# Prologue of a two-layer graph network: adjacency turned ahead of x, four late loads on another queue, two groups of POOL's additions in the other order

**Trace summary.** How to read it: one execution, slowest core, us unless ns; L and a number is a source line. 1 busy time by engine, 2 the same in 40 slices (tenths; PEclk the granted TensorE clock), 3 DMA queues, 4 the chain that set the end, 5 groups by cost and what they waited for, 6 DMA issues and landing times.

```text
span 1783.2 us, 22557 instructions
## 1 busy us (share of the span) xinstructions
PE 1629.1 (91%) x7658; PEld 591.3 (33%) x7658; DVE 1581.0 (89%) x2134; ACT 1100.7 (62%) x1351; POOL 1504.4 (84%) x719
## 2 busy tenths in 40 slices
PE   3799599999999999999999999999999999998873
PEld 3587133333333333333333333333333332222210
DVE  2756799999999999999999999999999999888864
ACT  2101167767777777677677777777676766655654
POOL 1603199999999999999999999999999999887774
PEclk9999899999999999999999999999999999999986
DMA  6004101111111111111111111111111112222211
GB/s 169 1 8 119 40 31 43 37 44 48 49 37 37 56 42 43 43 43 37 49 48 44 37 37 49 49 42 43 43 37 37 55 36 72 68 79 70 61 49 48
DMA packets 87367, 88.13 MB, mean 49 GB/s; under 512 B 58610, under 2 KB 61234, under 8 KB 87252
## 3 DMA queue, kind: packets, MB, share of 16 engines
q1 hardware_dynamic: 83860, 84.39, 15.6%
q10 hardware_dynamic: 3072, 1.25, 0.4%
q0 software_dynamic: 320, 1.05, 0.2%
HBM read 79.44 MB, written 7.21 MB: 49 GB/s over the span
## 4 chain that ended last, share of the span: by engine, by line
PE 25%; DVE 20%; issue 15%; POOL 13%; DMA 11%; ACT 4%; SPq 1%; POOLq 0%; DVEq 0%
DVE junk L1190 13%; POOL ring L1073 10%; PE scores L825 10%; PE mixed L852 8%; DMA recip_scratch<-recip 4%; DMA recip_b<-recip_scratch 4%; DVE ring L1194 3%; POOL mixed_n L1081 3%; PE scores L832 3%; DMA max_b<-max_scratch 3%; ACT ring L967 2%; PE small L810 2%; PE extra L887 2%; DVE acted L1116 1%; ACT acted L1015 1%
## 5 line engine op out<-in xcount | busy, mean ns | idle before, releaser
L1073 POOL TENSOR_TENSOR ring<-ring,max_b 128x1024 f32<-128x1024 f32 x576 | 1349.1, 2379 | 55.9 <-DVE ring L1194 35.6
L1190 DVE CUSTOM_DVE_ANT_0 junk<-scores,graph 128x1024 bf16<-128x1024 f32 x576 | 700.7, 1216 | 56.2 <-PE scores L825 50.8
L1194 DVE SCALAR_TENSOR_TENSOR ring<-scores,graph_turned 128x1024 f32<-128x1024 f32 x576 | 702.7, 1220 | 0.0
L825 PE MATMUL scores<-x_turned,y 64*128 64x512 f32 x2304 | 627.1, 630 | 29.4 <-DVE ring L1194 28.0
L852 PE MATMUL mixed<-ring,x_rows 128*64 128x512 f32 x2304 | 553.6, 600 | 14.9 <-ACT ring L967 14.8
L962 ACT ACTIVATE ring<-ring 128x1024 f32<-128x1024 f32 x288 | 304.2, 1056 | 211.1 <-POOL ring L1073 209.1
L825 PEld LDWEIGHTS scores<-x_turned,y 64*128 64x128 f32 x2304 | 184.1, 186 | 423.8 <-issue 216.8
L970 ACT ACTIVATE ring<-ring 128x1024 f32<-128x1024 f32 x288 | 300.8, 1044 | 0.0
L967 ACT ACTIVATE ring<-ring 128x1024 f32<-128x1024 f32 x288 | 300.0, 1042 | 0.0
L852 PEld LDWEIGHTS mixed<-ring,x_rows 128*64 128x64 f32 x2304 | 161.4, 139 | 246.7 <-issue 154.6
L832 PE MATMUL scores<-mask,far 128*64 128x512 fp8e4 x1152 | 181.1, 394 | 0.0
(11 more groups left out here) (129 smaller groups left out, 902.1 us busy)
## 6 DMA issues: line engine op xcount, KB each, us to landing
max_b<-max_scratch SPq DMA_DIRECT2D x72, 512.0 KB, 3.6
recip_b<-recip_scratch SPq DMA_DIRECT2D x144, 128.0 KB, 2.8
graph<-in_adj SPq DMA_DIRECT2D x16, 512.0 KB, 4.5
y<-h_scratch SPq DMA_DIRECT2D x32, 128.0 KB, 4.4
x_scratch<-rows SPq DMA_DIRECT2D x8, 256.0 KB, 2.8
x_rows<-x_scratch SPq DMA_DIRECT2D x16, 128.0 KB, 2.4
sum_scratch<-mixed_s SPq DMA_DIRECT2D x128, 2.0 KB
h_scratch<-h_acc SPq DMA_DIRECT2D x8, 256.0 KB, 3.0
```

The costliest lines, as they stand in the source:

```text
L825: last = nc.tensor.matmul(scores[:, g % 2, half(a)], y[part(a), j % 2, t * P:(t + 1) * P], x_turned[part(a), n % 2], start=True, stop=(t % ...
L1073: nc.gpsimd.tensor_tensor(place(g), place(g), max_b[:, j % 2], ALU.subtract).then_inc(s_sub, 1)
L1190: nc.vector.tensor_tensor_reduce(out=junk[:], in0=scores[:, g % 2], in1=graph[:, t], scale=1.0, scalar=LOWEST, op0=ALU.mult, op1=ALU.max, ...
L1194: nc.vector.scalar_tensor_tensor(out=place(g), in0=scores[:, g % 2], scalar=TINY, in1=turned[:, t], op0=ALU.add, op1=ALU.mult).then_inc(s_ ...
```

**Timings so far.**

- median of 3 runs: 1785.02 us (1777.45 to 1785.55)
- profiled execution, its own time / its span: 1784.97 us / 1783.2 us
- mean granted TensorE clock: 0.974
- busy, PE / DVE / POOL / ACT: 91% / 89% / 84% / 62%
- prologue's end (VectorE's last flag): 183.75 us after the span's start

**Task.**

```python
def diffusion(x0):                       # layer 0, support0 = support1 = adj, K = 2
    x_stack = [x0]
    for support in (adj, adj):
        x1 = einsum('ij,bjk->bik', support, x0)
        x2 = 2.0 * einsum('ij,bjk->bik', support, x1) - x0
        x_stack += [x1, x2]
    return einsum('bnf,fo->bno', concatenate(x_stack, -1), weight) + bias

def gat_layer(x, graph, W, b):           # layer 1: 8 heads, then one output layer
    h = x @ W
    s = einsum('bnd,bmd->bnm', h, h) * graph
    s = where(s == 0.0, -1e16, s)
    return einsum('bnm,bmd->bnd', softmax(s, axis=2), h) + b

x = layernorm(x + diffusion(x))
heads = [gat_layer(x, adj, Wh[h], bh[h]) for h in range(8)]
out = leaky_relu(gat_layer(leaky_relu(concatenate(heads, -1)), adj, W_out, b_out))
return layernorm(x + out)
```

**Patch.** TensorE and ScalarE take all eight tiles of adj first and then the four pairs of x; the turning of w_head, its product and VectorE's two reductions of it move behind tiles 5 and 6. The loads of w_first, bias0 and the two halves of out_bias go from ScalarE's queue to the end of SyncE's first loads. POOL does the eight additions into `turned` ahead of the eight of the bias, and each of the latter waits for the mark of its tile. The first adjacency product waits for seven u parts at its start and for the eighth at its last step.

```diff
--- before.py
+++ after.py
@@ -203,6 +203,11 @@
             for b in range(B // 2):
                 sp.dma_start(x0[:, :, b * C:(b + 1) * C],
                              x[b].rearrange("(t p) c -> p t c", p=P)).then_inc(s_x[b // 2], 16)
+            sp.dma_start(w_first[:], wh[:, 0, :].rearrange("(a h) d -> a h d", a=1).broadcast_to([P, H, D])
+                         ).then_inc(s_wf, 16)
+            sp.dma_start(bias0[:], b0.rearrange("(a c) -> a c", a=1).broadcast_to([P, C])).then_inc(s_b, 16)
+            for k in range(2):
+                sp.dma_start(out_bias[k * C:(k + 1) * C], bout.rearrange("(c k) -> c k", k=1)).then_inc(s_b, 16)
 
             sp.wait_ge(s_wc, 1)
             for k in range(2):
@@ -227,25 +232,20 @@
                 act.dma_start(wk[k * C:(k + 1) * C], w0.rearrange("(k c) o -> c k o", c=C)).then_inc(s_wk, 16)
             for k in range(2):
                 act.dma_start(w_head[k * C:(k + 1) * C], wh.rearrange("h c d -> c h d")).then_inc(s_wh, 16)
-            act.dma_start(w_first[:], wh[:, 0, :].rearrange("(a h) d -> a h d", a=1).broadcast_to([P, H, D])
-                          ).then_inc(s_wf, 16)
-            act.dma_start(bias0[:], b0.rearrange("(a c) -> a c", a=1).broadcast_to([P, C])).then_inc(s_b, 16)
-            for k in range(2):
-                act.dma_start(out_bias[k * C:(k + 1) * C], bout.rearrange("(c k) -> c k", k=1)).then_inc(s_b, 16)
-
-            for b in range(NP):
-
-                for t in range(2 * b, 2 * b + 2):
-                    act.wait_ge(s_tr, t + 1)
-                    nc.scalar.activation(adj_hi[:, :, t * P:(t + 1) * P], adj_banks(t), ACT.Copy).then_inc(s_ahi, 1)
-                if b == 0:
+
+            for t in range(NT):
+                act.wait_ge(s_tr, t + 1)
+                nc.scalar.activation(adj_hi[:, :, t * P:(t + 1) * P], adj_banks(t), ACT.Copy).then_inc(s_ahi, 1)
+                if t == NT - 3:
 
                     act.wait_ge(s_wtr, 1)
                     for k in range(2):
                         nc.scalar.activation(w_t[:, :, k, :], bank[:, 4, :].rearrange("p (h c) -> p h c", h=H),
                                              ACT.Copy).then_inc(s_wtc, 1)
+                if t == NT - 2:
                     act.wait_ge(s_m, 1)
                     nc.scalar.activation(m_table[:], m_banks, ACT.Copy).then_inc(s_mhi, 1)
+            for b in range(NP):
 
                 act.wait_ge(s_xtr, b + 1)
                 nc.scalar.activation(xt(b), x_banks(b).rearrange("p t n -> p (t n)"), ACT.Copy).then_inc(s_xtc, 1)
@@ -288,18 +288,19 @@
             pool.wait_ge(s_wabs, 2)
             nc.gpsimd.tensor_tensor(w_head[:], w_head[:], w_first[:], ALU.subtract).then_inc(s_wc, 1)
 
+            for j in range(NT):
+
+                pool.wait_ge(s_alo, NT)
+                nc.gpsimd.tensor_tensor(turned[:, j], adj_hi[:, j].bitcast(F32), adj_lo[:, j].bitcast(F32),
+                                        ALU.add).then_inc(s_gt, 1)
             pool.wait_ge(s_b, 48)
             for t in range(NT):
                 pool.wait_ge(s_ud, t + 1)
+                pool.wait_ge(s_bad, NT + t + 1)
                 nc.gpsimd.tensor_tensor(x0[:, t].rearrange("p (b c) -> p b c", b=B),
                                         x0[:, t].rearrange("p (b c) -> p b c", b=B),
                                         bias0[:].rearrange("p (a c) -> p a c", a=1).broadcast_to([P, B, C]),
                                         ALU.add).then_inc(s_own, 1)
-            for j in range(NT):
-
-                pool.wait_ge(s_alo, NT)
-                nc.gpsimd.tensor_tensor(turned[:, j], adj_hi[:, j].bitcast(F32), adj_lo[:, j].bitcast(F32),
-                                        ALU.add).then_inc(s_gt, 1)
             for t in range(NT):
 
                 pool.wait_ge(s_sum, t + 1)
@@ -334,10 +335,6 @@
                                         ALU.add).then_inc(s_wbd, 1)
 
 
-            dve.wait_ge(s_wh, 32)
-            nc.vector.tensor_reduce(seen[:, 0:H], w_head[:], AX_X, ALU.max).then_inc(s_wabs, 1)
-            nc.vector.tensor_reduce(least[:, 0:H], w_head[:], AX_X, ALU.min).then_inc(s_wabs, 1)
-
             for t in range(NT):
                 dve.wait_ge(s_ahi, t + 1)
                 nc.vector.tensor_tensor(adj_lo[:, :, t * P:(t + 1) * P], adj_banks(t),
@@ -347,6 +344,10 @@
                 nc.vector.scalar_tensor_tensor(out=junk[:, 0:P], in0=graph[:, t, t * P:(t + 1) * P], scalar=1.0,
                                                in1=ident[:], op0=ALU.mult, op1=ALU.mult,
                                                accum_out=diag[:, t:t + 1]).then_inc(s_bad, 1)
+                if t == NT - 3:
+                    dve.wait_ge(s_wh, 32)
+                    nc.vector.tensor_reduce(seen[:, 0:H], w_head[:], AX_X, ALU.max).then_inc(s_wabs, 1)
+                    nc.vector.tensor_reduce(least[:, 0:H], w_head[:], AX_X, ALU.min).then_inc(s_wabs, 1)
             for b in range(NP):
                 dve.wait_ge(s_x[b], 32)
             for t in range(NT):
@@ -438,27 +439,27 @@
         @block.tensor
         def _(pe):
             pe.wait_ge(s_id, 1)
-            for b in range(NP):
-
-                for t in range(2 * b, 2 * b + 2):
-                    pe.wait_ge(s_adj[t], 16)
-                    if t >= 2:
-                        pe.wait_ge(s_alo, t - 1)
-                    for j in range(NT):
-                        last = nc.tensor.transpose(adj_banks(t)[:, j, :], graph[:, t, j * P:(j + 1) * P], ident[:])
-                    last.then_inc(s_tr, 1)
-                if b == 0:
+            for t in range(NT):
+                pe.wait_ge(s_adj[t], 16)
+                if t >= 2:
+                    pe.wait_ge(s_alo, t - 1)
+                for j in range(NT):
+                    last = nc.tensor.transpose(adj_banks(t)[:, j, :], graph[:, t, j * P:(j + 1) * P], ident[:])
+                last.then_inc(s_tr, 1)
+                if t == NT - 3:
 
                     pe.wait_ge(s_wh, 32)
                     for h in range(H):
                         last = nc.tensor.transpose(bank[:, 4, h * C:(h + 1) * C], w_head[0:C, h, :], ident[0:C, 0:C])
                     last.then_inc(s_wtr, 1)
+                if t == NT - 2:
                     pe.wait_ge(s_wtc, 2)
                     for h in range(H):
                         wt = w_t[:, h].rearrange("p k c -> p (k c)")
                         last = nc.tensor.matmul(m_banks[:, h].rearrange("p k c -> p (k c)"), wt, wt,
                                                 start=True, stop=True)
                     last.then_inc(s_m, 1)
+            for b in range(NP):
 
                 pe.wait_ge(s_x[b], 32)
                 if b == 1:
@@ -479,7 +480,7 @@
                     last = nc.tensor.matmul(bank[:, 4 * (t % 2) + b, 0:4 * C], xt(b)[:, t * P:(t + 1) * P],
                                             wbd[:, 0:2].rearrange("p k b c -> p (k b c)"), start=True, stop=True)
                 last.then_inc(s_u, 1)
-            pe.wait_ge(s_ud, NT)
+            pe.wait_ge(s_ud, NT - 1)
 
             def adj_product(t, hi, lo, fresh):
 
@@ -489,6 +490,8 @@
                         pe.wait_ge(s_vlo, NT - 1)
                     if fresh and j == NT - 1:
                         pe.wait_ge(s_vlo, NT)
+                    if t == 0 and j == NT - 1 and lo is u_lo:
+                        pe.wait_ge(s_ud, NT)
                     nc.tensor.matmul(bank[:, t % 2, :], adj_hi[:, j, cols], hi[:, j, :], start=(j == 0), stop=False)
                     if j == 0 and lo is u_lo:
```

**Predicted.** In the prologue TensorE's products set the end, each waiting in turn; the attention stage moves forward unchanged. Savings of 7 + 2 + 11.5 = 20.5 us take 1785.0 to 1764.5 us, range 1757 to 1772 us.

**Outcome.** Run time went down by 1.6%.

| | before | after |
|---|---|---|
| median | 1781.24 us (4 runs, 1770.13 to 1785.55) | 1752.73 us (4 runs, 1745.71 to 1759.06) |
| profiled execution, its own time / span | 1784.97 / 1783.2 us | 1745.71 / 1743.9 us |
| weights' product starts | 48.06 us | 35.05 us |
| first adjacency product starts | 65.94 us | 51.21 us |
| prologue's end (VectorE's last flag) | 183.75 us | 155.85 us |

The ratio is 0.984, 95% interval 0.9809 to 0.9871. The medians are 28.5 us apart and the prologue's ends 27.9 us: the gain lies in the prologue. The part behind it, which the change doesn't touch, took between 1588.0 and 1603.4 us in the eight profiles of this study, in no order that goes with the edits; the profiled execution after had a short one.

The account below looks back on a forecast made before the run.

Parts of the forecast that it names:

- first term: Prologue, wait for x: the weights' product starts at 41 us instead of 48.06 us, 7 us saved.
- The start of the weights' product: Prologue: four pairs of x at about 1.97 us follow its landing, product starts at 41 us, 7 us saved.
- Turning adj ahead of x: Prologue, TensorE: the adjacency is turned while x is under way, so only four pairs follow the landing; 7 us saved.
- The wait for seven u parts instead of eight: Before the first adjacency product: it waits for VectorE's last but one u part, not the last; 2 us saved.
- POOL's additions against the marks: Prologue: additions run from near 40 to 59 us, when the marks begin; no TensorE standstill, 11.5 us saved.
- The route to slower: Prologue: w_first lands at 61 us, additions until 83 us hold the first mark, TensorE stands some 16 us; 1788 us, 3%.
- The other fear: Prologue, u part: the additions slow VectorE's u parts, about half of the gain goes, 1775 us.

**Why the prediction was right in its mechanisms and too small in its first term.**

The change made the kernel 28.5 us faster (1781.24 to 1752.73 us, ratio 0.984, 0.9809 to 0.9871); the forecast was 20.5 us and 1764.5 us, with a range of 1757 to 1772 us that missed it. Of the 11.8 us between 1764.5 and 1752.7 us, 8.0 us is the larger gain; 3.8 us lies in the kernel before, whose median went from 1785.02 to 1781.24 us with a fourth run. The cause of the gain is in the prologue, whose end (VectorE's last flag) moved 27.9 us, from 183.75 to 155.85 us, and it has three parts. The largest is that POOL's additions into the turned adjacency no longer hold VectorE's marks while TensorE needs what follows them: undone alone, this costs 12.7 us. Turning all of adj ahead of x is worth 7.1 us, and x landing earlier 5.6 us.

- **The start of the weights' product was the step that failed.** The prediction let x land at 33.84 us as before, put four turns of 1.97 us behind it, and had the product start at 41 us, 7 us early; it named w_first as a competitor of x's loads, but gave that no price. The product started at 35.05 us, 13.0 us early. SyncE's issue of x's loads shrank from 26.77 to 17.32 us, and TensorE turned x from 29.58 us on without a wait, 4.3 us earlier. From there to the product it needed 5.5 us and not 7: the 1.97 us taken for every pair is that of the first pair behind the wait for x, and the later pairs took 1.04 us each already before the change. With w_first's load alone put back on ScalarE's queue, x's issue took 26.02 us again, TensorE waited for x until 33.70 us, and the product started at 40.82 us, 7.1 us later and close to the predicted 41; the prologue ended 5.7 us later. So that part of the change which the sum left out, moving w_first behind x, was worth 5.7 us. With the bias loads alone put back nothing was lost (prologue's end 155.22 us).

- **Turning adj ahead of x was right as a mechanism.** With only the old order of turning put back the product started at 42.16 us and the prologue ended 7.1 us later than after the change. What the old order waited for first, once the loads were moved, was w_head (13.94 us), not x. ScalarE's share had been overlooked: before the change it was issuing loads until 19.36 us and could copy no turned tile until then; with all four loads put back it was free only at 19.40 us, and adj was turned by 35.1 us, about when x would have been there. Moving w_first cures both.

- **The wait for seven u parts instead of eight came out as forecast.** Predicted 2 us; the first adjacency product waited 0.28 us instead of 2.01 us, and the stretch from the weights' product to it took 16.2 us instead of 17.9 us. This wait was not undone alone.

- **POOL's additions against the marks were right as a mechanism, and the largest single part; their start was luck.** The forecast had the additions run from about 40 to 59 us; they ran from 39.94 to 59.00 us. But it got there from an issue of x that ends at 32.35 us and some 5 us for w_first to land; the issue ended at 23.07 us, and w_first took 14.4 us to land, so that two errors of some 9 us cancel. Nor did the marks begin only at 59 us, as forecast: VectorE came to the first at 52.80 us and was held, and the standstill stayed away because TensorE still had two products to do. The forecast took 11.5 us off for the standstill of 9.12 us and the slow restart, and from the first adjacency product to the prologue's end 13.2 us went. Most of the 1.7 us more goes with the wait for the u parts: before the change, TensorE did its first product, behind the 2.01 us wait, partly at a lowered clock (granted 0.87 over 60 to 70 us; after the change 1.00), which the sum had left out: that product took 8.1 us, and 6.6 us after. With POOL's order alone put back (the bias additions first) TensorE stood for 12.32 us and the prologue ended 12.7 us later, although x's earlier landing was kept: the early start alone gives no protection. With the order kept and only the bias additions' wait for the marks taken away, the first mark lasted 17.48 us, TensorE stood for 8.98 us and the prologue ended 11.3 us later. So both halves are needed: the additions beside the weights' product, and the bias additions away from the marks.

- **The route to slower did not come, but part of it was near.** It had w_first land at 61 us, the additions end at 83 us and the time rise to 1788 us. That price does not follow from the rows: before the change the additions ended at 86.14 us, so a mark held until 83 us would have ended some 3 us earlier than then, an estimate of 1782 us. w_first did land later than before: POOL's subtraction that waits for it started at 37.62 us, against 33.03 us. The first mark was therefore held until 59.55 us, and v_lo was ready 1.65 us before TensorE's third product came to it. With the bias loads alone put back that room was gone: the additions ended 0.87 us later, the product had started 1.1 us earlier, and TensorE waited 0.26 us. The other fear, that the additions slow VectorE's u parts, did not come either: its subtractions there took their usual 0.68 to 0.69 us.

Undone one at a time the three parts cost 5.6 us (loads), 7.1 us (order of turning) and 12.7 us (POOL's order), 25.4 us of the 27.9; the rest would be the relaxed wait, 1.7 us by the rows, and what the parts share.

Run times agree with the prologue only to some us: the stage behind it took 1588.0 to 1603.4 us in eight profiles whatever the edit. What sets that spread was not tried.

**What to carry to other kernels.**

Put a load that is needed late behind the urgent ones on the same queue: 512 KB on another queue stretched the issue of x's four loads from 17.3 to 26.0 us and held the whole prologue by 5.7 us. Then look at what waits for the load that was put back: here w_first landed late enough to leave 1.65 us. When one engine's instruction grows many times its usual length, look for what runs beside it, and move that to a stretch where the first engine does work that isn't held; then look at what else the mover issues, since any of its instructions may do the same. When a prediction names a competitor that goes, price it.

**What the runs showed of the hardware.**

**A VectorE mark waited out a whole series of POOL's additions, not one.** The mark (a comparison from f32 to bf16 in SBUF, 0.68 us alone) lasted 17.04, 6.75, 16.94, 1.74, 17.48 and 8.74 us for the first tile in six kernels, and in each ended about half a us behind POOL's last addition in a row, up to sixteen of them. In the two kernels where the additions were over before VectorE came to it (57.99 against 58.36 us, 54.54 against 58.56 us) it took 0.68 us. VectorE's subtractions from PSUM in the u part ran beside the same additions at their usual 0.68 to 0.69 us. The Trainium skill, "SBUF — State Buffer", section "Who interferes with whom", says that such a comparison can need the pair of SBUF ports that VectorE shares with GpSimd, that an instruction with at most one SBUF input outside those modes does not, and that whichever comes first holds the pair for the whole instruction. The traces agree on which instructions are held; they differ on how long, since one addition lasts 2.4 us, and in five of the six kernels the mark waited through two to ten more that began after it. That the port pair is what holds it, no run here shows.

**A load that is slow by itself slowed an urgent one on another queue.** The bytes moved in 40 slices of 1.25 us from 0 to 50 us, first with the loads moved, then with w_first alone back on ScalarE's queue:

```profile
GB/s 0 118 306 326 277 359 288 289 299 276 295 296 329 356 349 370 257 204 217 219 186 51 46 45 36 45 45 42 51 68 0 0 7 0 0 0 0 0 0 0
```

```profile
GB/s 0 111 301 299 286 337 315 288 285 282 289 289 338 340 354 359 288 225 134 65 57 72 101 116 155 91 186 70 12 7 0 0 0 0 0 0 0 0 0 0
```

Until 20 us both move adj and what runs beside it at some 300 GB/s. With the loads moved, x's rest follows at 186 to 219 GB/s (21 to 26 us) and w_first behind it at 36 to 68 GB/s; with w_first on its own queue the two run together at 57 to 72 GB/s from 23.75 to 27.5 us, and x lands only at 33.7 us. The Trainium skill, "DMA: Bandwidth & Descriptors", section "Queues, rings and completion order", says that each DMA engine takes packets from the queues it has work for in turn. That agrees with x being held to the pace of w_first, but no run isolated why w_first is slow.

**TensorE's granted clock fell with the standstills ahead of the third adjacency product.** It was 0.76 over the 10 us behind the 9.12 us standstill before the change, and 0.58 over the stretch that held the end of the 12.32 us standstill with POOL's order put back. Before the change it was 0.50 from 89.8 to 94.5 us, the lower of the two levels (1.2 GHz), and matmuls started 0.43 us apart there (92.58, 93.01 and 93.44 us) where 0.23 us is usual. With no standstill, after the change, it stayed at 1.00 from 60 to 100 us. Not every wait shows so in the records: behind the 4.96 us wait for x before the change the granted clock is 1.00, though the eight turns there took 1.97 us instead of 1.04; behind the 4.82 us wait with w_first put back it is 0.50 from 33.7 to 36 us. What makes the difference stays open.
